# Row attention in 64x64 tiles, with its residual transposed into the output banks

**Trace summary.** The page is one execution under the profiler, slowest core; times in us unless marked ns, Lnnn a source line. Parts: engine busy times, 40 slices in busy tenths (PEclk is TensorE's granted clock), DMA queues, the critical chain, the costliest instruction groups (busy, mean ns, idle before and its releaser), DMA issues.

```text
span 203.7 us, 6305 instructions
## 1 busy us (share of the span) xinstructions
PE 182.6 (90%) x2620; PEld 148.1 (73%) x2620; DVE 145.8 (72%) x333; ACT 147.8 (73%) x253; POOL 70.7 (35%) x120
## 2 busy tenths in 40 slices
PE   1996497999999899999999988879899999999992
PEld 1985375778867687787777766657788888888871
DVE  0379465697799677977779988957975785775751
ACT  2342779768769966688666995685978878878871
POOL 8988054663364446644566314400000000000000
PEclk9999999999999999999999999999999999999999
DMA  6979900000000000000000000000123322323324
GB/s 130 212 149 208 177 5 13 8 0 3 0 3 3 0 3 3 0 3 3 5 0 3 3 0 3 0 3 0 40 68 73 85 55 71 75 67 72 86 55 103
DMA packets 35916, 9.12 MB, mean 45 GB/s; under 512 B 35888, under 2 KB 35888, under 8 KB 35888
## 3 DMA queue, kind: packets, MB, share of 16 engines
q1 hardware_dynamic: 35408, 8.60, 19.5%
q10 hardware_dynamic: 288, 0.12, 0.3%
q0 software_dynamic: 192, 0.00, 0.1%
HBM read 4.52 MB, written 4.19 MB: 43 GB/s over the span
## 4 chain that ended last, share of the span: by engine, by line
PE 68%; DVE 14%; ACT 12%; issue 2%; DMA 2%; POOL 1%; POOLq 0%; SPq 0%; DVEq 0%
PE s_bank L438 7%; PE o_bank L584 7%; PE pt_bank L460 7%; PE qk_bank L551 7%; PE s_bank L560 6%; PE o_bank L473 6%; PE qk_bank L420 6%; PE s_bank L450 5%; PE o_bank L570 3%; PE pt_bank L494 3%; PE o_bank L484 2%; ACT v_bd L671 2%; DVE image L863 2%; PE o_bank L385 2%; PE s_bank L396 2%
## 5 line engine op out<-in xcount | busy, mean ns | idle before, releaser
L365 POOL TENSOR_TENSOR scores_s<-scores_s,row_max 128x512 f32<-128x512 f32 x32 | 32.8, 1045 | 49.3 <-DVE row_max L844 49.3
L926 DVE TENSOR_TENSOR h_bd<-qk_bank,bias_h 64x512 f32<-64x512 f32 x32 | 22.1, 689 | 16.4 <-PE qk_bank L551 15.9
L839 DVE TENSOR_TENSOR scores_s<-s_bank,score_bias 128x512 f32<-128x512 f32 x32 | 20.6, 686 | 18.2 <-PE s_bank L438 18.1
L661 ACT ACTIVATE q_t<-qk_bank,bias_qs 128x512 f32<-128x512 f32 x16 | 11.0, 688 | 19.8 <-PE qk_bank L420 19.8
L359 POOL TENSOR_SCALAR xn<-image,rstd,shift 128x32 f32<-128x32 f32 (+1 forms) x42 | 19.8, 487 | 9.7 <-PE o_bank L450 8.1
L664 ACT ACTIVATE k_bd<-qk_bank,bias_k_bd,head_mask 128x512 f32<-128x512 f32 x32 | 23.1, 776 | 0.0
L460 PE MATMUL pt_bank<-ident,scores_s 128*128 128x128 f32 x128 | 20.6, 284 | 2.7 <-ACT image L645 1.2
L473 PEld LDWEIGHTS o_bank<-v_bd,probs_t 128*64 128x64 f32 x512 | 17.7, 137 | 7.4 <-issue 5.0
L473 PE MATMUL o_bank<-v_bd,probs_t 128*64 128x66 f32 x512 | 21.6, 227 | 0.0
L678 ACT ACTIVATE probs_t<-pt_bank 128x512 f32<-128x512 f32 x32 | 17.9, 608 | 4.9 <-PE pt_bank L460 4.8
L460 PEld LDWEIGHTS pt_bank<-ident,scores_s 128*128 128x128 f32 x128 | 13.8, 142 | 9.2 <-issue 6.1
(11 more groups left out here) (104 smaller groups left out, 338.0 us busy)
## 6 DMA issues: line engine op xcount, KB each, us to landing
x_in<-in_x_dram SPq DMA_DIRECT2D x28, 128.0 KB, 3.3
out_dram<-y_out SPq DMA_DIRECT2D x28, 128.0 KB, 2.1
x_in<-in_x_dram SPq DMA_DIRECT2D x8, 64.0 KB, 2.7
out_dram<-y_out SPq DMA_DIRECT2D x8, 64.0 KB, 2.4
rel_run<-in_L_conv_rel_pos_dram ACTq DMA_DIRECT2D x4, 28.2 KB
bias_qkv<-in_L_conv_b_qkv_dram POOLq DMA_DIRECT2D x6, 0.2 KB, 3.4
w_qkv_bd<-in_L_conv_W_qkv_dram SPq DMA_DIRECT2D x2, 48.0 KB, 2.6
bias_fg<-in_L_conv_bf_dram SPq DMA_DIRECT2D x4, 0.0 KB
```

Source lines behind the costliest of these rows:

```text
L365: pool.tensor_tensor(p, p, row_max[i % 2][:, half].unsqueeze(2).to_broadcast([P, NW, Q]), ALU.subtract).then_inc(s_shifted, 1)
L926: dve.tensor_tensor(h_bd[i % 2][half].rearrange("j s p b q c -> j (s p b) q c")[:, :, q], h_bank[half, :].rearrange("p (n c) -> p n c", c= ...
```

**Starting point.**

- time, median of 3 runs: 205.39 us (205.34 to 205.42)
- the profiled execution: 205.43 us, span 203.7 us
- TensorE matmul busy: 182.6 us (90% of the span)
- VectorE busy: 145.8 us (72%)
- ScalarE busy: 147.8 us (73%)
- GpSimd busy: 70.7 us (35%)
- granted TensorE clock: 1.00
- chain that ended last: PE 68%, DVE 14%, ACT 12%, issue 2%, DMA 2%

**Computes.**

```python
x = x + L0(gn(x), W_qkv, b_qkv, rel_pos, W_out, b_out)      # window attention
x = x + L1(gn(x), Wf, bf, Wg, bg, Wh, bh)                    # row attention

def L1(x, Wf, bf, Wg, bg, Wh, bh):
    f = jnp.einsum('bhwc,ck->bhwk', x, Wf) + bf              # k = 8
    g = jnp.einsum('bhwc,ck->bhwk', x, Wg) + bg
    h = jnp.einsum('bhwc,co->bhwo', x, Wh) + bh
    scores = jnp.einsum('bhik,bhjk->bhij', f, g)             # 64 x 64 for each row
    return jnp.einsum('bhij,bhjo->bhio', jax.nn.sigmoid(scores), h)
```

**Change tried.** The gate scores, and the gates times h, were matmuls in tiles of 128 rows by 64 columns with operands padded by zeros for parity p (g) or q (h). Now both run in tiles of 64x64, and h is stored without padding and moved in one instruction. The residual is transposed by matmuls into the two banks `y_bank`, and the gates times h accumulate on it (`start=False`), so that ScalarE's move of the residual is gone and `finish` is a copy. h has two banks. The gates occupy both banks of `s_bank`, f and g both banks of `qk_bank`. The orders of TensorE, ScalarE and VectorE change as the diff shows; the second group normalization's root is taken one chunk later.

```diff
--- before.py
+++ after.py
@@ -153,8 +153,10 @@
         x1n = [sb(f"x1n{u}", [P, T]) for u in range(2)]
 
         f_bd = [sb(f"f_bd{u}", [P, 2, 2, 2, W]) for u in range(2)]
-        g_bd = [sb(f"g_bd{u}", [P, 2, 2, 2, W]) for u in range(2)]
-        h_bd = [sb(f"h_bd{u}", [P, 2, 2, 2, 2, C]) for u in range(2)]
+
+
+        g_bd = [sb(f"g_bd{u}", [P, 2, 2, W]) for u in range(2)]
+        h_tok = [sb(f"h_tok{u}", [P, 2, 2, 2, C]) for u in range(2)]
         gate_t = [sb(f"gate_t{u}", [P, 2, 2, 2, W]) for u in range(2)]
         y_out = [sb(f"y_out{u}", [P, RP, 2, C]) for u in range(2)]
 
@@ -168,8 +170,8 @@
         o_bank = (o0_bank, o1_bank)
         xt_bank = (pt_bank[:, 0], pt_bank[:, 1], o0_bank, o1_bank)
 
-        fg_bank, h_bank, y_bank, gate_bank, res_bank = (qk_bank[:, 0], s_bank[:, 0]), qk_bank[:, 1], o1_bank, s_bank[:, 1], o0_bank
-        gn_bank = ((qk_bank[:, 0], o0_bank), (o0_bank, pt_bank[:, 0]))
+        fg_bank, h_bank, gate_bank, y_bank = (qk_bank[:, 0], qk_bank[:, 1]), (o0_bank, o1_bank), s_bank, pt_bank
+        gn_bank = ((qk_bank[:, 0], o0_bank), (o0_bank, o0_bank))
 
         def x_bank(i):
 
@@ -186,7 +188,7 @@
         params_row = sem("params_row")
         made = sem("made")
         v_cleared = sem("v_cleared")
-        g_cleared, h_cleared = sem("g_cleared"), sem("h_cleared")
+        g_cleared = sem("g_cleared")
         ones_set = sem("ones_set")
         made_step = sem("made_step")
         heads_set = sem("heads_set")
@@ -224,7 +226,6 @@
         fg_done, fg_moved = sem("fg_done"), sem("fg_moved")
         h_done, h_moved = sem("h_done"), sem("h_moved")
         gate_done, gate_ready = sem("gate_done"), sem("gate_ready")
-        res_done, res_moved = sem("res_done"), sem("res_moved")
         y_done, y_ready = sem("y_done"), sem("y_ready")
         stored = [sem(f"stored{u}") for u in range(2)]
 
@@ -339,7 +340,6 @@
 
             for u in range(UNROLL):
                 pool.memset(g_bd[u][:], 0.0).then_inc(g_cleared, 1)
-                pool.memset(h_bd[u][:], 0.0).then_inc(h_cleared, 1)
 
             pool.memset(batch_sel[:], 1.0).then_inc(made_step, 1)
             pool.wait_ge(made_step, steps + 4)
@@ -545,44 +545,56 @@
 
             def project_h(i):
                 pe.wait_ge(x1n_ready, i + 1)
-                if i:
-                    pe.wait_ge(h_moved, 2 * i)
+                if i == 0:
+                    pe.wait_ge(o_ready, 2 * CHUNKS - 1)
+                elif i == 1:
+                    pe.wait_ge(ot_moved, CHUNKS)
+                else:
+                    pe.wait_ge(h_moved, i - 1)
                 for t in range(RP):
-                    last = pe.matmul(h_bank[:, t * P:(t + 1) * P], x1n[i % 2][:, t * P:(t + 1) * P], w_h[:, :], start=True, stop=True)
+                    last = pe.matmul(h_bank[i % 2][:, t * P:(t + 1) * P], x1n[i % 2][:, t * P:(t + 1) * P], w_h[:, :],
+                                     start=True, stop=True)
                 last.then_inc(h_done, 1)
 
             def gate_scores(i):
+
                 pe.wait_ge(fg_moved, FG_PARTS * (i + 1))
-                gates = gate_bank.rearrange("j (s b p i) -> j s p b i", s=2, b=2, p=2)
+                if i == 0:
+                    pe.wait_ge(s_moved, 2 * CHUNKS)
+                    pe.wait_ge(v_moved, 2 * CHUNKS)
                 for s in range(2):
-                    for p in range(2):
-                        for q in range(2):
-                            last = pe.matmul(gates[q * W:(q + 1) * W, s, p], g_bd[i % 2][:, p, s, q], f_bd[i % 2][:, s, q],
-                                             start=True, stop=True)
+                    for m in range(2):
+                        for p in range(2):
+                            q, rows = (m + p) % 2, slice(p * HALF, (p + 1) * HALF)
+                            last = pe.matmul(gate_bank[q * W:(q + 1) * W, p, s * P:(s + 1) * P], g_bd[i % 2][rows, s, q],
+                                             f_bd[i % 2][rows, s, q].rearrange("k b i -> k (b i)"), start=True, stop=True)
                 last.then_inc(gate_done, 1)
 
             def transpose_residual(i):
-                if i:
-                    pe.wait_ge(res_moved, i)
-                else:
-                    pe.wait_ge(o_ready, 2 * CHUNKS - 1)
-                for t in range(RP):
-                    last = pe.transpose(res_bank[:, t * P:(t + 1) * P], image[:, i * T + t * P:i * T + (t + 1) * P], ident[:, :])
-                last.then_inc(res_done, 1)
-
-            def gate_values(i):
-                pe.wait_ge(gate_ready, i + 1)
-                pe.wait_ge(h_moved, 2 * i + 2)
+
                 if i:
                     pe.wait_ge(y_ready, i)
                 else:
-                    pe.wait_ge(ot_moved, CHUNKS)
-                y = y_bank[:, :].rearrange("i (p q b c) -> i p q b c", p=2, q=2, b=2)
+                    pe.wait_ge(x1_done, X1_PARTS * CHUNKS)
+                for p in range(2):
+                    for q in range(2):
+                        at = i * T + (2 * p + q) * P
+                        pe.matmul(y_bank[:, q, p * P:(p + 1) * P], image[:, at:at + P], ident[:, :], start=p == 0, stop=False,
+                                  is_transpose=True, skip_group_check=True)
+
+            def gate_values(i):
+
+                pe.wait_ge(gate_ready, i + 1)
+                pe.wait_ge(h_moved, i + 1)
                 for p in range(2):
                     for b in range(2):
-                        for s in range(2):
-                            last = pe.matmul(y[s * W:(s + 1) * W, p, :, b], gate_t[i % 2][:, s, b, p], h_bd[i % 2][:, s, p, b],
-                                             start=True, stop=True)
+                        for m in range(2):
+                            for q in range(2):
+                                s, rows = (m + q) % 2, slice(q * HALF, (q + 1) * HALF)
+                                at = p * P + b * C
+                                last = pe.matmul(y_bank[s * W:(s + 1) * W, q, at:at + C], gate_t[i % 2][rows, p, s, b],
+                                                 h_tok[i % 2][rows, s, p, b], start=False, stop=p == 1 and b == 1,
+                                                 skip_group_check=True)
                 last.then_inc(y_done, 1)
 
             i = CHUNKS - 2
@@ -601,27 +613,24 @@
 
             i = CHUNKS - 1
             transpose_scores(i, 0)
-            project_h(0)
+            project_fg(1)
             transpose_scores(i, 1)
             transpose_o(i - 1)
-            pe.wait_ge(s_moved, 2 * CHUNKS)
-            project_fg(1)
             weigh_values(i, 0)
             pe.wait_ge(exp_done, 2 * i + 2)
             project(i - 1)
             gate_scores(0)
             weigh_values(i, 1)
+
+            project_h(0)
+            transpose_o(i)
+            project_fg(2)
+            project(i)
+            project_h(1)
             transpose_residual(0)
-
-            transpose_o(i)
-            project_h(1)
-            project(i)
-            project_fg(2)
             gate_values(0)
             gate_scores(1)
             transpose_residual(1)
-            pe.wait_ge(x1_done, X1_PARTS * CHUNKS)
-            group_moments(1, 1)
             for i in range(1, CHUNKS):
                 if i + 1 < CHUNKS:
                     project_h(i + 1)
@@ -631,6 +640,11 @@
                 if i + 1 < CHUNKS:
                     gate_scores(i + 1)
                     transpose_residual(i + 1)
+                if i == 1:
+                    pe.wait_ge(h_moved, 3)
+                    group_moments(1, 1)
+                if i == 2:
+                    pe.wait_ge(gn_step, GN_STEPS * 3 + 4)
 
         @block.scalar
         def _(act):
@@ -715,19 +729,12 @@
                 for p in range(2):
                     f_rows = slice(p * HALF, p * HALF + 2 * KP)
                     g_rows = slice(p * HALF + 2 * KP, (p + 1) * HALF)
-                    act.activation(g_bd[u][f_rows, p], rows[g_rows], ACT.Identity, bias=bias_fg[g_rows, :]).then_inc(fg_moved, 1)
+                    act.activation(g_bd[u][f_rows], rows[g_rows], ACT.Identity, bias=bias_fg[g_rows, :]).then_inc(fg_moved, 1)
 
             def gates(i):
                 act.wait_ge(gate_done, i + 1)
-                act.activation(gate_t[i % 2][:].rearrange("j s b p i -> j (s b p i)"), gate_bank,
+                act.activation(gate_t[i % 2][:].rearrange("j p s b i -> j p (s b i)"), gate_bank[:, :, 0:T // 2],
                                ACT.Sigmoid).then_inc(gate_ready, 1)
-
-            def move_residual(i):
-                act.wait_ge(res_done, i + 1)
-                if i >= 2:
-                    act.wait_ge(stored[i % 2], sum(transfers(k % ROWS) for k in range(i % 2, i, UNROLL)))
-                act.activation(y_out[i % 2][:].rearrange("p t b c -> p (t b c)"), res_bank[:, :],
-                               ACT.Identity).then_inc(res_moved, 1)
 
             i = CHUNKS - 2
             exponentials(i, 0)
@@ -739,23 +746,20 @@
```

(65 more changed lines are left out.)

**Effect.** The kernel now needs 1.0% more time.

The changed kernel takes 207.5 us (median of 17 executions, 207.25 to 208.54), the kernel before 205.45 us beside it (205.34 to 207.57): ratio 1.0103, 95% interval 1.0085 to 1.0121. It is slower by about 2.1 us, in the direction forecast and inside the stated range, near its lower end, but by less than half of the 5.6 us forecast. Executions of both kernels spread by 1 to 2 us with TensorE's granted clock. The two profiled executions took 205.43 and 207.26 us, 1.83 us apart, and the spans differ by 1.8 us.

The account below looks back on a forecast made before the run. Row attention, bound by TensorE at 3.82 us a chunk, was to become bound by a TensorE-ScalarE loop of 4.1 us. Loop +3.6, table loads and root +2.8, end -0.5 sum to +5.9 us; predicted 211.0 us, range 207.0 to 213.0.

Parts of the forecast that it names:

- ScalarE's new order closes a loop: Row attention: gates times h, f and g projection, their move, gates and handovers form a loop of 4.1 us a chunk.
- the pace: Row attention, the 12 steps from chunk 1 to 13: 0.3 us more each, adding 3.6 us.
- the table loads: Second normalization's root in row attention: two loads and the root, formerly in slack, now add 2.8 us.
- Gates times h in 64x64 tiles: Row attention on TensorE: 32 instructions of half the columns, allowed 0.95 us a chunk against 1.02 before.
- the forecast's own way to a faster kernel: Row attention: gates times h near 0.45 us, loop 3.6 us, Sigmoid load's 1.28 us kept; 203.9 us, faster given 0.07.
- TensorE's own work of a chunk: Row attention: TensorE's own sum was to fall from 3.82 to about 3.4 us a chunk.
- The steady part together: Row attention from chunk 1 to 13: +3.6 us for the longer loop and +2.8 us for loads and root.
- at the start I count nothing: Start of row attention: Sigmoid load's 1.28 us leaves the chain, but residual transposes wait for last x1 and previous finish; counted nothing.
- The end: Last two chunks of row attention: the f and g move no longer stands between them, 0.5 us less.

**Why the prediction was right in direction and wrong in size.**

**Main cause of the outcome: ScalarE's new order closes a loop.** ScalarE moves f and g out of PSUM and applies the sigmoid to the gates. It was forecast that the move of f and g for chunk i+2, now ahead of the gates of chunk i+1, makes a loop: gates times h, f and g projection, their move, gates. The trace after shows it at 4.00 us a chunk (4.1 forecast), where TensorE alone set 3.82 us before. With ScalarE's order of before put back, and all else of the change kept, the kernel took 198.75 us against 207.5: the order costs 8.75 us, more than the 6.7 us that all the rest of the change brings (205.45 - 198.75). By the steps in the two traces about 7.0 us of the 8.75 are the pace, 12 x (4.00 - 3.42), and about 1.7 us the table loads, which cost more inside the closed loop. This step of the prediction held.

**Gates times h in 64x64 tiles was mis-sized.** I allowed 0.95 us for its 32 instructions, from the 1.03 us that 32 instructions in 64x64 tiles, with 128 columns each, took in the window stage. With 64 columns they took 0.69 us, 0.62 us back to back; the forecast's own way to a faster kernel had 0.45. The loop was 0.1 us shorter for it, after 0.18 us more for the projection behind it (0.61 us on the chain, with the time until ScalarE could start, against 0.43). TensorE's own work of a chunk was forecast at 3.4 us, and with ScalarE's order of before it showed as 3.38 (0.62 + 0.58 + 0.63 + 0.66 + 0.89), but by luck: gates times h took 0.33 us less than allowed, and f and g, gate scores and residual transposes 0.15, 0.13 and 0.07 us more.

**The table loads, forecast at +2.8 us, cost 2.8 us and then 0.9 us more.** From 150.46 to 153.25 us ScalarE loads Sqrt, takes the root and loads Sigmoid, each load 1.28 us; TensorE had 3.3 us of idle time in that step. Behind it the granted clock was 0.50 to 0.51 from 154 to 157 us (0.79 as the mean of 150 to 158), after 1.00, and the next chunk took 4.91 us. With the root replaced by a copy, so that no table is loaded there, the kernel took 203.94 us, 3.6 us less, and the clock of that execution was 0.996 over its span. The Trainium skill (ScalarE: Activation LUTs, "What ACT_TABLE_LOAD costs") gives 1283 ns for a load and about 1380 ns for a drain beside it. The load agrees; the drain doesn't show here: the next instruction starts within 0.02 us, and two loads less took 2.58 us off that step, so the measurement decides.

**The steady part together** came to +5.82 us from chunk 1 to 13, where +6.4 was forecast: about 12 x 0.18 for the pace, 2.8 for the loads and 0.9 for the clock. That the two are so near is partly luck, as the pace cost 1.4 us less than the 3.6 forecast, and the 0.9 us of the clock, which the forecast did not have, make up for most of it.

**The step that failed: "at the start I count nothing".** The prediction took the start of row attention to be as late as before, with the Sigmoid load gone from the chain and new waits of the residual transposes set against it. Row attention's chunk 1 began 2.93 us earlier. Of this, 2.23 us were there by 21 us, in a part of the program where I had looked at nothing, although the diff takes away two zero fills of 128x1024 on GpSimd and halves two more. In the kernel before, a VectorE instruction on two elements a partition lasted 2.86 us, until GpSimd's fills ended, right on the chain to the first normalization; after the change it lasted 0.65 us. Two runs show that the two large fills, those of padded h, are the cause of 1.8 of the 2.23 us. Two unused fills put into the changed kernel start the normalization 1.80 us later and bring its time to 209.1 us in the one execution of four at the changed kernel's usual clock of 0.992 (the other three, at 0.970 to 0.975, took 210.84 to 211.33). The kernel before, with these fills moved to when GpSimd is idle, starts it 1.79 us earlier and takes 203.66 us against 205.45. The other 0.4 us fit the halved fills of g, which no run tried alone. The Trainium skill (SBUF — State Buffer, "Who interferes with whom") says that GpSimd and those VectorE instructions that use two ports exclude each other for whole instructions. The durations here agree, and the instruction was held across all four fills, which follow each other without a gap; that it is the port, and not something else that the two engines share, was not tried.

The rest of the 2.93 us lies after the window stage. From the end of the last exponential, gates times h of chunk 1 started 12.26 us later before (133.85 to 146.11) and 11.74 us after (131.44 to 143.18). So of the 1.28 us of the Sigmoid load, which left this chain, 0.5 us were gained on balance. The residual transposes of chunk 1 did wait as forecast, 1.32 us for the copy of chunk 0's result; how the rest divides was not tried. Another 0.2 us came just ahead, where the f and g projection (0.58 us) stands in place of the h projection (0.89 us) between two groups of transposes.

**The end was mis-sized too:** -1.16 us and not -0.5, as the last step needs no move of f and g and the matmuls in it are shorter (0.67 against 1.12 us for the last gates times h).

Sum in the traces: -2.93 + 5.82 - 1.16 = +1.73 us, against 1.83 us between the two profiled executions. Forecast: 0 + 6.4 - 0.5 = +5.9 us, which would give 211.3 us; the prediction says 211.0. The difference of 4.2 us is 0.6 us in the steady part, 2.2 us the earlier start of the first normalization, 0.7 us the rest of the start, 0.7 us the end.

**What to carry to other kernels.**

When an order is changed on an engine that is not the bottleneck, follow one item all around the loop and add the durations: here 4.00 us of a chain over two engines outlasted 3.4 us of TensorE work. Go through the diff for what it removes in the setup, too, and look there for a tiny instruction with a long duration: 2.86 us for two elements a partition, beside 0.14 us for one, stood in the profile before, and moving two fills gave 1.8 us. A stall inside a TensorE stage can be paid twice: here once as 2.8 us of a longer step and again as 0.9 us at the lower clock behind it.

**What the runs showed of the hardware that I had not expected.**

- Fills on GpSimd held up a small VectorE instruction from SBUF to SBUF until they ended (2.86, 2.24, 0.89 and 0.65 us, each time to the end of the last large fill within 0.03 us), while VectorE's one-element instruction ran in 0.14 us beside a GpSimd operation.
- In 64x64 tiles 32 instructions took 1.03 us with 128 columns each and 0.62 us with 64: 32 and 19 ns each.
- After 3.27 us of idle TensorE in row attention the granted clock was 0.50 to 0.51 from 154 to 157 us, and then 1.00 again. After 2.33 us of idle time at the start it was 0.54 and 0.61 over 22 to 30 us, in the profiled execution of the kernel with two unused fills. The kernel before had a longer idle stretch there, 2.95 us up to 21.43 us, and its granted clock in the profiled execution stayed at 1.00, so the fall does not follow every such stall; what decides it stays open.
